# A graph layer that gathers neighbour rows: eight own places a row and eight places shared by four tiles

### Which function is being tuned?

```python
h = jnp.maximum(_layernorm(x), 0.0)
x = x + neighbour_max(h, adj)      # per row, elementwise max of h over the neighbours; 0 if there are none
h = jnp.maximum(_layernorm(x), 0.0)
Wh = h @ W                         # 128 x 128
e = leaky_relu(Wh @ a[:128] + (Wh @ a[128:]).T, 0.2)
attention = softmax(where(adj > 0, e, -9e15), axis=1)
x = x + elu(attention @ Wh)
```

### Which lines change?

A row now has eight places of its own, always gathered and, where its list is shorter, pointing at a row of zeros. What a row's list holds beyond eight is written as a number that joins node and tile (`store`). Once a group, the eight largest such numbers of a partition are chosen out of the four tiles' 32, split back into node and tile, and gathered into eight places which the partition shares among the four tiles; how many of them are gathered, two at least, is counted once a group. VectorE merges each shared place into each of the four tiles' maxima under a mask that is 1 for the tile that owns it (`share`). The clearing on ScalarE goes, the add to x and the statistics are done once for a group of four tiles, and the second layer's work on a group is done up to three tiles later. GpSimd's loop is unrolled, and SyncE reports landed rows once a group. A row that needs more than it has places for is still sent to the slow path.

```diff
-SURE = 8
+OWN = 8
+OVER = SLOTS - OWN
+SHARED = 8
+SURE = 2
...
-        G = sb("G", [P, 2, SLOTS, D])
+        G = sb("G", [P, T, D])
+        own_rows = G[:, 0:2 * OWN].rearrange("p (b k) d -> p b k d", b=2)
+        shared_rows = G[:, 2 * OWN:T].rearrange("p (b k) d -> p b k d", b=2)
...
-            def gather(b, k):
+            def gather_own(t, k):
+                b = t % 2
                 pool.indirect_dma_start(
-                    G[:, b, k, :], None, h_ext, bass.IndirectOffsetOnAxis(ap=idx[:, b, k:k + 1], axis=0),
-                    bounds_check=N + P - 1, oob_is_err=False).then_inc(gathered[b], 16)
-            def gather_while(b, k, n):
+                    own_rows[:, b, k, :], None, h_ext, bass.IndirectOffsetOnAxis(ap=idx[:, b, k:k + 1], axis=0),
+                    bounds_check=N + P - 1, oob_is_err=False).then_inc(own_landed[b], 16)
+            def gather_shared(g, k):
+                b = g % 2
+                pool.indirect_dma_start(
+                    shared_rows[:, b, k, :], None, h_ext, bass.IndirectOffsetOnAxis(ap=shared_idx[:, b, k:k + 1], axis=0),
+                    bounds_check=N + P - 1, oob_is_err=False).then_inc(shared_gathered[b], 16)
+            def gather_while(g, k, n):
                 with pool.If(n > k):
-                    gather(b, k)
-                    if k + 1 < SLOTS:
-                        gather_while(b, k + 1, n)
-            with pool.Fori(0, T // 2) as i:
-                for b in range(2):
-                    pool.wait_ge(lists_ready, 2 * i + b + 1)
-                    pool.wait_ge(zeroed, 2 * i + b + 1)
-                    pool.sem_inc(turn, 1)
-                    for k in range(SURE - 2):
-                        gather(b, k)
-                    n = pool.value_load(n_slots[0:1, b:b + 1], min_val=0, max_val=SLOTS)
-                    for k in range(SURE - 2, SURE):
-                        gather(b, k)
-                    gather_while(b, SURE, n)
+                    gather_shared(g, k)
+                    if k + 1 < SHARED:
+                        gather_while(g, k + 1, n)
+            for t in range(T):
+                g, q = t // GR, t % GR
+                pool.wait_ge(lists_ready, t + 1)
+                if t >= 2:
+                    pool.wait_ge(merged, t - 1)
+                for k in range(OWN):
+                    gather_own(t, k)
+                if q == GR - 1:
+                    pool.wait_ge(shared_listed, g + 1)
+                    if g >= 2:
+                        pool.wait_ge(sharing, GR * SHARED * (g - 1))
+                    n = pool.value_load(n_slots[0:1, g % 2:g % 2 + 1], min_val=0, max_val=SHARED)
+                    for k in range(SURE):
+                        gather_shared(g, k)
+                    gather_while(g, SURE, n)
...
-            def zero(t):
-                if t >= 2:
-                    act.wait_ge(merged, t - 1)
-                act.memzero(G[:, t % 2, SURE:, :]).then_inc(zeroed, 1)
...
             def pack_all(t, k):
                 if k == 0:
                     if t:
-                        pe.wait_ge(slots_known, t)
+                        pe.wait_ge(counted, t)
+                    if t % GR == 1 and t >= GR:
+                        pe.wait_ge(slots_known, t // GR)
...
-            def turn_counts(t):
-                pe.wait_ge(counted, t + 1)
-                pe.matmul(p_key[0:1, KEYS:KEYS + P], counts[:, t, 1:2], ident[:], start=True, stop=True).then_inc(most_turned, 1)
+            def turn_counts(g):
+                pe.wait_ge(pooling, len(POOL) * (g + 1))
+                pe.wait_ge(counted, min(GR * (g + 1) + 1, T))
+                pe.matmul(p_key[0:1, KEYS:KEYS + P], n_shared[:, g:g + 1], ident[:], start=True, stop=True).then_inc(most_turned, 1)
...
+            def choose(g):
+                wait_list(GR * g + GR - 1, "stored")
+                V.max(chosen[:], code[:].rearrange("p q k -> p (q k)")).then_inc(pooling, 1)
+            def number(g):
+                wait_pool(g, "chosen")
+                V.tensor_scalar(less[:], chosen[:], -1.0, None, ALU.add)
+                V.tensor_scalar(none_left[:], chosen[:], 0.5, None, ALU.is_lt)
+                V.tensor_scalar(some_left[:], chosen[:], 0.5, None, ALU.is_gt, ALU.add, accum_out=n_shared[:, g:g + 1]).then_inc(pooling, 1)
+            def split_number(g):
+                wait_pool(g, "numbered")
+                V.tensor_scalar(shared_node[:], less[:], N - 1, None, ALU.bitwise_and)
+                V.tensor_scalar(of_tile[:], less[:], 12, None, ALU.logical_shift_right).then_inc(pooling, 1)
+            def own_tile(g):
+                wait_pool(g, "split")
+                V.scalar_tensor_tensor(shared_idx[:, g % 2, :], none_left[:], zero_row[:], shared_node[:], ALU.mult, ALU.max)
+                V.tensor_tensor(owner[:, g % 2], of_tile[:].unsqueeze(1).to_broadcast([P, GR, SHARED]), tile_no[:], ALU.is_equal).then_inc(pooling, 1)
+            def most_rows(g):
+                dve.wait_ge(most_turned, g + 1)
+                V.tensor_reduce(n_most[:], p_key[0:1, KEYS:KEYS + P], axis=X, op=ALU.max).then_inc(slots_known, 1)
+            def slots(g):
+                dve.wait_ge(slots_known, g + 1)
+                then(V.tensor_scalar(n_slots[:, g % 2:g % 2 + 1], n_most[:], float(SURE), float(SHARED), ALU.max, ALU.min))
+            def landing(g):
+                b = g % 2
+                then(V.scalar_tensor_tensor(landed[:, b:b + 1], n_slots[:, b:b + 1], 16.0, landed[:, b:b + 1],
+                                            ALU.mult, ALU.add).then_inc(shared_listed, 1))
             def merge(t, part):
+                rows_of = own_rows[:, t % 2, part * GB:(part + 1) * GB, :].rearrange("p k d -> p (k d)")
                 if part == 0:
-                    dve.wait_ge(rows_landed, t + 1)
+                    dve.wait_ge(own_landed[t % 2], 16 * OWN * (t // 2 + 1))
                     dve.wait_ge(first_used, NB * (t + 1))
+                    V.tensor_tensor(acc_of(t), acc_of(t), rows_of, ALU.max).then_inc(merging, 1)
                 else:
-                    wait_merge(t, f"part{part - 1}")
-                last = V.tensor_tensor(acc_of(t), acc_of(t), G[:, t % 2, part * GB:(part + 1) * GB, :].rearrange("p k d -> p (k d)"), ALU.max)
-                if part == SLOTS // GB - 1:
-                    last.then_inc(merged, 1)
-                else:
-                    last.then_inc(merging, 1)
+                    wait_merge(t, "part0")
+                    V.tensor_tensor(acc_of(t), acc_of(t), rows_of, ALU.max).then_inc(merged, 1)
...
+            def share(g, k):
+                b = g % 2
+                if k == 0:
+                    wait_merge(GR * g + GR - 1, "quarter")
+                    dve.wait_ge(shared_landed, g + 1)
+                for q in range(GR):
+                    if k:
+                        dve.wait_ge(sharing, GR * (SHARED * g + k - 1) + q + 1)
+                    V.scalar_tensor_tensor(row_max[:, b, q, :], shared_rows[:, b, k, :], owner[:, b, q, k:k + 1],
+                                           row_max[:, b, q, :], ALU.mult, ALU.max).then_inc(sharing, 1)
+            def add_rows(g):
+                tiles = slice(GR * g, GR * (g + 1))
+                dve.wait_ge(sharing, GR * SHARED * (g + 1))
+                V.tensor_tensor(x_sb[:, tiles, :], x_sb[:, tiles, :], row_max[:, g % 2], ALU.add).then_inc(final, 1)
+            def sums(g):
+                wait_final(g, "added")
+                for q in range(GR):
+                    last = V.bn_stats(stats[:, q, :], x_sb[:, GR * g + q, :])
+                last.then_inc(final, 1)
+            def moments(g):
+                wait_final(g, "summed")
+                for q in range(GR):
+                    last = V.bn_aggr(mv[:, GR * g + q, :], stats[:, q, :])
+                last.then_inc(final, 1)
+            def ready(g):
+                tiles = slice(GR * g, GR * (g + 1))
+                wait_final(g, "moments")
+                V.tensor_scalar(rstd[:, tiles], mv[:, tiles, 1:2].rearrange("p t o -> p (t o)"), EPS, None, ALU.add).then_inc(var_ready, 1)
...
                 of = t - 2
                 g, q = t // GR, t % GR
                 collect(t, 0)
-                if of >= 1:
-                    moments(of - 1)
+                if q == 0 and g >= 1:
+                    choose(g - 1)
                 find_most(t)
                 if of >= 0:
                     merge(of, 0)
+                if q == 0 and g >= 1:
+                    number(g - 1)
                 drop_most(t)
-                if of >= 1:
-                    ready(of - 1)
                 collect(t, 1)
                 find_more(t)
+                if q == 0 and g >= 1:
+                    split_number(g - 1)
                 count_rows(t)
                 if of >= 0:
                     merge(of, 1)
+                if q == 0 and g >= 1:
+                    own_tile(g - 1)
+                if q == 1 and g >= 2:
+                    add_rows(g - 2)
```

(168 more changed lines are left out.)

67 lines of the change are left out of this document (35 added, 32 removed).

### Where does the old version spend its time?

One profiled execution on the slowest core, in us unless ns is written; L12 is line 12 of the kernel. 1 busy time (PEld: TensorE's weight loads), 2 busy tenths in 40 slices (PEclk: granted clock), 3 DMA queues, 4 the chain that ended last, 5 costly groups with the idle time before them and its releaser, 6 DMA issues.

```text
span 780.3 us, 21576 instructions
## 1 busy us (share of the span) xinstructions
PE 649.9 (83%) x8727; PEld 576.0 (74%) x8727; DVE 585.9 (75%) x1602; ACT 469.3 (60%) x565; POOL 375.6 (48%) x379
## 2 busy tenths in 40 slices
PE   0479888789879899869899988688989998997992
PEld 0257676677768778758677776588989998997992
DVE  6646878777968978858888887788559759758873
ACT  4889889788979999969999997632220002002001
POOL 4006777777677667775767677660004004004000
PEclk9999999999989999979999999899999999999997
DMA  9735766665755757655756754660051033000001
GB/s 326 246 122 188 278 225 205 251 234 193 279 210 195 276 206 261 240 187 203 271 199 233 264 182 138 228 247 1 2 194 49 2 119 125 1 2 9 20 1 30
DMA packets 36817, 129.52 MB, mean 166 GB/s; under 512 B 6752, under 2 KB 19296, under 8 KB 32624
## 3 DMA queue, kind: packets, MB, share of 16 engines
q1 hardware_dynamic: 22288, 104.99, 35.8%
q0 software_dynamic: 10272, 21.06, 8.8%
q10 hardware_dynamic: 4160, 2.10, 0.9%
HBM read 107.09 MB, written 21.04 MB: 164 GB/s over the span
## 4 chain that ended last, share of the span: by engine, by line
PE 31%; issue 22%; POOL 18%; DVE 15%; ACT 7%; DMA 4%; POOLq 2%; DVEq 0%; ACTq 0%; SPq 0%
POOL G L391 18%; PE psB L810 12%; PE psA L810 11%; DVE weights L1183 6%; DMA G<-h_rows,idx 3%; DVE acc L938 3%; PE psB L702 3%; ACT arena L429 3%; PE psA L673 1%; PE psA L663 1%; ACT arena L442 1%; ACT r_all L456 1%; ACT arena L436 1%; PE psB L685 1%; POOLq L408 1%
## 5 line engine op out<-in xcount | busy, mean ns | idle before, releaser
L391 POOL DMA_INDIRECT G<-h_rows,idx x321 | 339.0, 1056 | 171.9 <-issue 147.0
L702 PE MATMUL psB<-h,arena 128*128 128x128 bf16 x3072 | 218.6, 223 | 39.2 <-DVE acc L938 36.5
L702 PEld LDWEIGHTS psB<-h,arena 128*128 128x128 fp8e4 x3072 | 186.4, 100 | 75.9 <-DVE acc L938 56.0
L1183 DVE SCALAR_TENSOR_TENSOR weights<-r_all,lam,arena 128x1024 f32<-128x1024 f32 x128 | 178.9, 1428 | 39.8 <-PE psA L810 21.5
L938 DVE TENSOR_TENSOR acc<-acc,psB 128x512 f32<-128x512 f32 x224 | 152.0, 678 | 57.5 <-PE psB L702 56.3
L442 ACT ACTIVATE arena<-psA 128x1024 fp8e4<-128x1024 f32 x128 | 131.3, 1026 | 32.9 <-PE psA L673 32.1
L436 ACT ACTIVATE arena<-psA 128x1024 fp8e4<-128x1024 bf16 x128 | 130.5, 1027 | 22.4 <-PE psA L663 20.9
L810 PE MATMUL psA<-Whg,weights 128*128 128x129 f32 x1024 | 120.2, 280 | 10.5 <-DVE weights L1183 10.5
L810 PEld LDWEIGHTS psA<-Whg,weights 128*128 128x128 f32 x1024 | 118.7, 196 | 12.3 <-issue 10.3
L810 PE MATMUL psB<-Whg,weights 128*128 128x129 f32 x1024 | 115.9, 275 | 8.3 <-DVE weights L1183 8.3
L810 PEld LDWEIGHTS psB<-Whg,weights 128*128 128x128 f32 x1024 | 114.8, 192 | 9.4 <-issue 5.5
(11 more groups left out here) (139 smaller groups left out, 542.2 us busy)
## 6 DMA issues: line engine op xcount, KB each, us to landing
arena<-in_adj SPq DMA_DIRECT2D x32, 2048.0 KB
maskT_rows<-arena SPq DMA_DIRECT2D x32, 512.0 KB
arena<-maskT_rows SPq DMA_DIRECT2D x4, 4096.0 KB, 14.3
G<-h_rows,idx POOLq DMA_INDIRECT x321
x_sb<-in_x SPq DMA_DIRECT2D x4, 512.0 KB, 6.1
h_rows<-r_all ACTq DMA_DIRECT2D x4, 512.0 KB, 6.0
out<-h SPq DMA_DIRECT2D x3, 512.0 KB, 3.2
out<-h SPq DMA_DIRECT2D x2, 256.0 KB, 2.3
```

Source lines behind the costliest of these rows:

```text
L391: pool.indirect_dma_start(G[:, b, k, :], None, h_ext, bass.IndirectOffsetOnAxis(ap=idx[:, b, k:k + 1], axis=0), bounds_check=N + P - 1, oo ...
L702: last = pe.matmul(p_G[c % 2][:, s * P:(s + 1) * P], first[:, t % 2, j, :], h3[:, j, part, :], start=part == 0, stop=part == 2)
L1183: V.scalar_tensor_tensor(weights[:, n % WB, :].rearrange("p (i r) -> p i r", i=SB), r_all[:, SP_ROWS * s:SP_ROWS * (s + 1)].rearrange("p ( ...
```

### What were the times without the change?

| | |
|---|---|
| median of three runs | 781.99 us (781.17 to 782.86) |
| the profiled execution: time, span | 782.47 us, 780.3 us |
| busy over the span: PE, DVE, ACT, POOL | 649.9, 585.9, 469.3, 375.6 us |
| start of the first collect (line 935) in tile 0 and in tile 31 | 48.6 us, 493.5 us |
| first and last gather (line 391) | 62.6 us, 524.6 us |
| one gather and the gap after it, in the chain at 302.68 us | 0.99 us, 0.30 us |
| chain that ended last: PE, issue, POOL, DVE, ACT, DMA | 31%, 22%, 18%, 15%, 7%, 4% |
| ends of the idle time ahead of line 1044, from 60 to 530 us | landed rows reported by SyncE, 42.1 us in 24 waits |

### What was predicted before the run?

GpSimd's gathers were taken to set the first stage's pace, with TensorE next after the change. The sum was 782 - 31 (shorter tiles) + 7 (late rows) - 4 (end) = 754 us, range 741 to 770.

### Did it help?

Slower: a run takes 8.9% more time than it did.

The changed kernel takes 851.47 us (849.53 to 853.89, four runs) against 782.42 us for the one before; the ratio is 1.0886, 95% interval [1.0853, 1.0919]. It is 8.9% slower, 69 us. The profiled execution has a span of 847.7 us against 780.3.

What follows compares the result with a forecast made beforehand.

Steps and rivals of the forecast that it cites:

- 1.3 us of issue: First stage, GpSimd: gathers at 1.36 us each, eight a tile plus shared ones, come to 12.2 us a tile.
- 1 us a group for rows that come late: First stage: shared gathers delay the next tile's rows, costing about 1 us for each of seven groups, 7 in the sum.
- The way to the other side: VectorE's masked maxima run unoverlapped, waiting for late shared rows; a tile grows to 14.7 us: 793 us; slower 0.07.
- forecast 12.3: First stage, VectorE: merges and counting go, masked maxima come; about +0.5 us overlapped, to 12.3 us a tile.
- forecast 12.0: First stage, ScalarE: loses a clearing of 1.07 us and comes to 12.0 us a tile.
- about 285: GpSimd's gathers in all: eight a tile and three or four a group, instead of 321.
- the next to set the pace: First stage: GpSimd stops setting the pace and TensorE, at 12.7 us a tile, is next.
- 31 less 7: First stage: 31 x 1.0 = 31 us gained, less 7 us for rows delayed by shared gathers.
- a tile of 13.3 to 13.4 us: First stage: TensorE's 12.7 us and some 0.6 us of hand-over make a tile, instead of 14.35.
- 4 us shorter: End: the last tile's own rows land some 4 us sooner, of which its 32 masked maxima take part back.

### Why was the prediction wrong?

**The outcome and its cause.** The forecast was 754 us; the kernel took 851.47 us against 782.42. The main cause is that the change removed, with the report of landed rows per tile, the only thing that kept a 2 MB load of adj (the adjacency matrix's rows for one tile) from running beside a tile's last gathers. The report sat in SyncE's in-order queue just ahead of the next load. With that wait alone put back the changed kernel took 783.85 us (67.6 us less); with the shared report moved one tile later as well it took 775.66 us; with the 30 later loads of adj left out it took 773.34 us; and the old kernel, with its load moved ahead of the report, took 839.75 us. In the changed kernel VectorE waits 82.3 us for the rows in a tile's own places, in waits of up to 9.4 us; with both repairs (the wait put back and the report moved) 12.8 us are left. Those 69.5 us account for nearly all of the 73.6 us by which the starts of the first and the last tile move closer together (506.7 against 433.1 us).

**The step that failed.** The prediction took rows to land in the changed kernel as they did before, as if the time of a gather ended with GpSimd's issue, and spoke of SyncE nowhere. It priced the gathers by their 1.3 us of issue and allowed 1 us a group for rows that come late. In the changed kernel the last own rows land 7.3 to 9.6 us after their gather in every second tile. Where the chain of waits shows it, they mostly took 2.4 to 2.6 us in the kernel before and 2.5 us with the loads left out. Against the 7 us that the sum allowed for late rows stand 82.3 us of waits. The change showed it: `tell_landed(t - 2)` left SyncE's loop over the tiles, which also issues the loads (a place that the shortened diff doesn't show). A removed wait was read as removed work.

**What the Trainium skill says of it.** "DMA: Bandwidth & Descriptors", section "Queues, rings and completion order", says that each DMA engine takes turns between the queues that have work for it, a packet at a time, and that the write that counts up a transfer's semaphore lands only after every earlier write of that engine, across its queues. By the second rule a gather behind a load is not reported until the load's earlier writes are done; the trace agrees as far as it goes, rows at 240.39 us and the load beside them at about 230.07 + 10.5 = 240.6 us. It does not follow that rows always wait for the whole load: without the later loads of adj, rows gathered at 459.60 us landed at 466.2 us, and the 4 MB load of the masks beside them at 473.3 us. Whether waiting for those writes or sharing the engines delays the gather more, no run here tells apart.

**The rival it named.** The way to the other side was VectorE's masked maxima running unoverlapped and waiting for late shared rows, 793 us. The direction came true and the mechanism did not. With 192 of the 256 maxima left out the kernel still took 843.33 us, and its first stage changed by 1 us. The rows whose lateness cost the time were the own ones.

**The sizes that held.** In the run with both repairs the busy time a tile is, from 240 us of stage and 13.97 us a tile, 12.4 us for VectorE (213.5 us; forecast 12.3) and 12.0 for ScalarE (206.3; forecast 12.0). GpSimd's 283 transfers were forecast as about 285.

**The sizes that did not.** Even the repaired kernel takes 775.66 us and not 754. TensorE was forecast as the next to set the pace, with 12.7 us a tile; it is busy 12.05 (207.0 us of 240), less than VectorE. The tiles average 13.97 us, so the first stage gains (14.35 - 13.97) x 31 = 12 us where 31 less 7 was forecast: a tile of 13.3 to 13.4 us was forecast, and from tile 6 on odd tiles take 12.7 to 13.9 us but every even one 14.0 to 16.9, at least 14.0 also where VectorE does not wait for rows. Part of it is that the shared gathers come ahead of the next tile's own ones on GpSimd: of the six waits of 0.2 to 4.1 us for own rows that are left, five are in the tiles that merge those next rows. One of them, of 3.3 us, has the 4 MB load of the masks beside it. Another part is likely VectorE's added work: between the starts of the first and the last tile it waits 22.6 us less for rows than before the change (12.8 against 35.4) but is busy 20.3 us more (371.1 against 350.8). No run left the masked maxima out of the repaired kernel, so how much they cost there is not shown. And the end was forecast 4 us shorter but is 6 us longer (774.0 - 481.2 = 292.8 against 286.8 us). The last group's 32 masked maxima stand in the chain of waits there as one piece:

```profile
520.35 8.50 DVE row_max L1132 x32
```

That is 8.50/32 = 0.27 us each. In the slow kernel the end took 292.9 us, and 287.8 with most of the maxima left out.

**Not settled.** The granted clock from 180 to 300 us fell from 0.97 to 0.90 with the change and was 0.99 with both repairs, a mean over stretches at 2.4 and at 1.2 GHz. The trace of the changed kernel gives the order. From 230 to 241 us, the late rows' own stretch, the clock is 1.00; TensorE is busy only 1.3 of the last 5 us of it and 0.2 of the next 3, and the clock is 0.59 from 241 to 244 us and 0.50, which is 1.2 GHz, from 244 to 248, when TensorE is busy again. So in this tile the fall follows the wait. Whether and by how much it lengthens the work behind it no run shows, as none changed the clock alone; the waits for rows leave only 73.6 - 69.5 = 4.1 us of the first stage for it and everything else. The other idea, that the waits once a group of TensorE for the chosen places (41.7 us) and of GpSimd ahead of the shared gathers (58.1 us, up to 8.5, which the profile gives no releaser for) set the pace, does not carry the result: nothing was done to them, and with both repairs they shrank to 15.6 and 17.3 us. What those are worth was not tried.

### What carries over to other kernels?

When a change takes a wait out of an in-order queue, list what stood behind that wait, and ask when each of those things will start now. A large transfer that nobody waits for closely can still decide when a small one lands: issue it right after the small ones have landed, as the old kernel did without saying so, and write such a hold down as a wait of its own, so that it does not vanish with the one that gave it. In a profile, tiles that alternate between a fast and a slow length while every engine's share falls can point, as here, to a phase between two streams, and the DMA share before and during a wait is the place to look.

### What did the runs show of the hardware that had not been expected?

- A gather of 128 rows of 512 bytes, issued 0.9 us behind a 2 MB load on another queue, landed 9.40 us after its issue, within 0.3 us of the load; without a large load beside it, it mostly took 2.4 to 2.6 us. Issued as the first of a series, while the load runs, it costs nothing that shows: in the kernel before, ten gathers follow each other every 1.3 to 1.4 us from 222.48 to 234.38 us, with a load issued at 223.79 us.
- On an engine that computes nothing, the order of two statements was worth 57 us of 782 in the old kernel, and one wait 68 of 851 in the new one.
- After TensorE had idled for most of 8 us (1.4 us busy from 236 to 244 us of the changed kernel), its granted clock was 0.50 for the next 4 us in which it was busy throughout, and 1.00 again from 251 us.
- A masked maximum over 128 elements (scalar_tensor_tensor) shows 345 ns, but in a row of 32 it comes every 0.27 us; the plain operations of the same width show 0.28 us.
